# Graph-attention layer of a two-layer graph network: the weighted sum before the projection, one exponential, the mask on GpSimd

## The chip, the cores and the metric

One core of a Trainium2 chip runs the whole program. The metric is the device time of one execution in microseconds (us); the median of three runs of the kernel before is 462.88 us (462.76 to 464.03). Engines are named as in the profile: PE (TensorE matmul) and PEld (its weight loads), DVE (VectorE), ACT (ScalarE), POOL (GpSimd) and SP (the queue that issues all DMAs here).

## The reference

The input is x, 16 graphs of 512 nodes with 128 features, and adj, 16 matrices of 512x512 integers. Two residual blocks follow each other: a gated graph network of three steps, and a graph attention.

```python
h = jnp.maximum(_layernorm(x), 0.0)
x = x + gated_graph_network(h, adj)      # three steps, below
h = jnp.maximum(_layernorm(x), 0.0)
x = x + graph_attention(h, adj)

# one step of the gated network
m = h @ weight[i];  aggr = A^T @ m       # A = (adj != 0)
h = gru_cell(aggr, h)                    # sigmoid, sigmoid, tanh

# graph attention
h = x @ W.T;  f_i = h @ a1;  f_j = h @ a2
e = f_i[:, :, None] + f_j[:, None, :]
e = where(e >= 0, e, 0.2 * e)            # leaky slope
att = softmax(where(adj > 0, e, -9e15), axis=2)
out = att @ h
```

## The kernel before

A graph is kept as four chunks of 128 nodes (C = 4, N = 512, D = 128). The kernel is a software pipeline over iterations i = 0 to 19. In iteration i graph i runs its first gated step (s = 0), graph i-1 the second, graph i-2 the third, graph i-3 its second normalisation (the function names `residual`, `x2_stats`, `turn_result`, and so on, guard it with `on(i, GA)`, GA = 3), and graph i-4 its attention (`on(i, GB)`, GB = 4). Each engine has one written-out list of calls; `full(i)` is the list of a steady iteration, and lists for the first and the last iterations stand before and behind it. Every engine works its list strictly in order, and waits are semaphores inside the called functions. SP loads x and adj two and more graphs ahead and stores the results in its own in-order list.

Products of the gated network are made in float32r from split operands: a value v is stored as v_hi, its rounding, and v_lo = v - v_hi, and three matmuls of 512 columns (`three`, L1245 to L1247) replace one; the neighbour sum needs two per chunk (L1261), since A is exact. So each state passes through an ACT copy (`hT_hi`, `nat_hi`, `agg_hi`) and a DVE or POOL subtraction (`hT_lo`, `nat_lo`, `agg_lo`).

Attention of a graph, in the kernel before:

- POOL makes the normalised h2n (`scale2` L291 and L293, `centre2` L284, `normed2` L300); PE turns it (`turn_normed` L1331), ACT stores h2T, PE multiplies by W and the two attention vectors in float32 (`project` L1347, 130 columns per chunk), ACT stores hp (`values`).
- PE spreads f_j over the partitions (`neighbour_terms` L1360) into PSUM bank G0. DVE adds the mask and takes the row maximum (`scores` L887, reading PSUM and `neg_ring`), and four tiny operations make two biases (`offsets` L898 to L904).
- ACT takes two exponentials per chunk, one for either side of the leaky slope (`exps` L463 and L464), and DVE takes their maximum with the row sum (`probabilities` L911).
- PE turns the probabilities (`turn_prob` L1377), ACT copies them (`turned_prob` L470), PE multiplies them by hp in float32 (`attend` L1392, 16 matmuls of 128 columns, two records each), and DVE scales and adds (`output` L930).

The mask `neg_ring` (0 or -2^53, bf16) and the matrix `A_ring` are made from the raw integers by two DVE operations of 2048 columns (`mask` L769, `adjacency` L763).

Of the kernel before, what the change touches and what calls it, by code (L numbers as in the profile page):

```python
# [20 lines left out]
F32 = mybir.dt.float32  # L21
# [4 lines left out]
ACT = mybir.ActivationFunctionType  # L26

P = 128
# [6 lines left out]
def graph_block(nc, x, adj, inner, outer, out):  # L35
# [32 lines left out]

    def h2T_parts(i, hi=C):

        return i - GA + (1 if not gru_done(i) else 1 if hi < C else 2)

    with ExitStack() as ctx:
# [64 lines left out]
        h2T = sb("h2T", [P, N])  # L138
        hp = sb("hp", [P, RING, C, D + 2])
        g = sb("g", [P, 2, C, N])  # L140
        gmax = sb("gmax", [P, 2, C])
        top = sb("top", [P, C])
        ltop = sb("ltop", [P, C])
        nb1 = sb("nb1", [P, 2, C])
        nb2 = sb("nb2", [P, 2, C])
        e1 = sb("e1", [P, 2, N])
        e2 = sb("e2", [P, 2, N])
        prob = sb("prob", [P, C, N])
        psums = sb("psums", [P, 2, C])
        rsum = sb("rsum", [P, 2, C])  # L150
        probT = sb("probT", [P, C, C, P])
# [17 lines left out]
        wa_made, wa_done = sem("wa_made"), sem("wa_done")  # L169

# [20 lines left out]
        hp_done, g_done, top_done, ltop_done, nb_done = (sem(n) for n in ("hp_done", "g_done", "top_done", "ltop_done", "nb_done"))  # L191
        exp_done, prob_done, prob_turned, probT_done = (sem(n) for n in ("exp_done", "prob_done", "prob_turned", "probT_done"))
        att_mm, rsum_done, out_done = sem("att_mm"), sem("rsum_done"), sem("out_done")
        last_probT_done = sem("last_probT_done")
# [49 lines left out]
        def _(pool):  # L244
# [108 lines left out]
        def _(act):  # L353
# [1306 lines left out]
```

## Time and profile before

| | |
|---|---|
| median of three runs | 462.88 us (462.76 to 464.03) |
| profiled execution, first to last instruction | 461.1 us |
| mean granted TensorE clock in it | 0.998 |
| PE / DVE / ACT / POOL busy | 449.4 / 423.1 / 352.6 / 159.3 us |
| one steady iteration | 26.8 us |

The profiled execution has a span of 461.1 us from its first to its last instruction; a run's time also holds what lies around that span. A matmul record lasts from issue to a modelled end, so consecutive records overlap: the distance from one start to the next is the price of one. DVE and ACT records overlap a little too, for the same reason.

### The profile page before, as it was taken

How to read it: one execution, taken by the hardware profiler on the slowest of the kernel's cores; microseconds unless marked ns; L12 is line 12 of the kernel's file. 1: busy time of each engine (PE TensorE's matmuls, PEld its weight loads, DVE VectorE, ACT ScalarE, POOL GpSimd, SP SyncE). 2: the span in 40 equal slices, each digit the busy share in tenths (PEclk: the TensorE clock that was granted, in tenths of full speed). 3: DMA queues.
4: the chain of work that ended last, by engine and by line, in shares of the span. 5: the costliest groups of instructions: out<-in, count | busy, mean ns of one | idle time of the engine just before them, and what ended most of it. 6: DMA issues, size and time to landing. Idle time of an engine off the chain costs nothing.

```text
span 461.1 us, 8208 instructions
## 1 busy us (share of the span) xinstructions
PE 449.4 (97%) x2612; PEld 382.7 (83%) x2612; DVE 423.1 (92%) x1101; ACT 352.6 (76%) x637; POOL 159.3 (35%) x165
## 2 busy tenths in 40 slices
PE   8999999999999999999999999999999999998985
PEld 7778778898888889888898988889898888887675
DVE  4988889999999999999999999999999999989986
ACT  3565767878879787887978788797978879695882
POOL 3233271262533326253332625333252623041110
PEclk9999999999999999999999999999999999999999
DMA  7320020301203030110303021020202100000001
GB/s 313 115 92 1 4 111 2 114 11 50 80 24 114 25 114 15 49 77 24 114 25 114 23 57 60 24 114 25 114 24 54 62 25 0 25 1 24 2 23 48
DMA packets 7675, 26.43 MB, mean 57 GB/s; under 512 B 848, under 2 KB 1360, under 8 KB 5584
## 3 DMA queue, kind: packets, MB, share of 16 engines
q1 hardware_dynamic: 7632, 25.90, 15.5%
q8 instruction: 22, 0.36, 0.3%
q14 instruction: 21, 0.17, 0.1%
HBM read 21.70 MB, written 4.19 MB: 56 GB/s over the span
## 4 chain that ended last, share of the span: by engine, by line
PE 91%; DVE 5%; ACT 1%; issue 1%; POOL 1%; DMA 1%; DVEq 0%
PE X L1261 19%; PE G L1392 10%; PE G L1377 5%; PE Z L1245 5%; PE R L1245 5%; PE R L1246 5%; PE R L1247 5%; PE Z L1247 5%; PE Z L1246 5%; PE X L1311 3%; PE G L1347 3%; PE HN L1247 2%; PE HN L1245 2%; PE HN L1246 2%; PE IN L1245 2%; PE IN L1247 2%
## 5 line engine op out<-in xcount | busy, mean ns | idle before, releaser
L1261 PE MATMUL X<-A_ring,nat_hi 128*128 128x512 f32 x192 | 76.5, 399 | 0.0
L1261 PE MATMUL X<-A_ring,nat_lo 128*128 128x512 f32 x192 | 75.2, 392 | 0.0
L278 POOL TENSOR_TENSOR hT_lo<-hT,hT_hi 128x512 fp32r<-128x512 f32 x19 | 25.1, 1321 | 116.2 <-ACT hT_hi L388 100.4
L1392 PEld LDWEIGHTS G<-hp,probT 128*128 128x128 f32 x480 | 59.0, 192 | 2.1
L1392 PE MATMUL G<-hp,probT 128*128 128x128 f32 x480 | 60.8, 275 | 0.0
L430 ACT ACTIVATE tz<-Z,bias 128x512 f32<-128x512 f32 x48 | 33.1, 691 | 28.4 <-PE Z L1247 27.1
L291 POOL TENSOR_SCALAR ve<-mv 128x4 f32<-128x4 f32 x16 | 8.8, 551 | 125.0 <-DVE mv L870 125.0
L463 ACT ACTIVATE e<-g,nb 128x512 f32<-128x512 f32 x64 | 46.1, 721 | 4.2 <-DVE nb L904 3.4
L464 ACT ACTIVATE e<-g,nb 128x512 f32<-128x512 f32 x64 | 45.5, 710 | 0.0
L911 DVE SCALAR_TENSOR_TENSOR prob<-e 128x512 f32<-128x512 f32 x64 | 42.9, 672 | 0.9 <-ACT e L464 0.7
L1261 PEld LDWEIGHTS X<-A_ring,nat_hi 128*128 128x128 f32 x192 | 36.1, 188 | 8.4 <-DVE nat_lo L796 0.8
L400 ACT CAST agg_hi<-X 128x512 fp32r<-128x512 f32 x48 | 27.9, 580 | 19.8 <-PE X L1261 19.2
L1261 PEld LDWEIGHTS X<-A_ring,nat_lo 128*128 128x128 f32 x192 | 36.1, 188 | 7.4
L802 DVE TENSOR_TENSOR agg_lo<-X,agg_hi 128x512 fp32r<-128x512 f32 x48 | 33.0, 687 | 9.9 <-ACT agg_hi L400 9.7
L470 ACT COPY probT<-G 128x512 f32<-128x512 f32 x60 | 34.9, 582 | 6.8 <-PE G L1377 6.7
L887 DVE CUSTOM_DVE_ANT_0 g<-G,neg_ring 128x512 f32<-128x512 f32 x60 | 37.7, 684 | 0.2 <-PE G L1355 0.2
L438 ACT ACTIVATE gn<-npre,outer_in 128x512 f32<-128x512 f32 x48 | 34.6, 720 | 3.2 <-DVE npre L821 2.9
L1377 PE MATMUL G<-ident,prob 128*128 128x128 f32 x240 | 36.2, 273 | 0.9 <-DVE prob L911 0.8
L837 DVE SCALAR_TENSOR_TENSOR fresh<-tz,gn 128x512 f32<-128x512 f32 x48 | 33.0, 688 | 4.3 <-ACT gn L438 4.1
L410 ACT ACTIVATE hnb<-HN,bias 128x512 f32<-128x512 f32 x48 | 33.0, 688 | 3.2 <-PE HN L1247 3.2
L829 DVE SCALAR_TENSOR_TENSOR kept<-tz,hT 128x512 f32<-128x512 f32 x48 | 33.8, 705 | 1.6 <-ACT tz L430 1.5
L1377 PEld LDWEIGHTS G<-ident,prob 128*128 128x128 f32 x240 | 28.3, 140 | 8.3 <-DVE prob L911 4.4
(149 smaller groups left out, 1247.9 us busy)
## 6 DMA issues: line engine op xcount, KB each, us to landing
adj_raw<-in_adj SPq DMA_DIRECT2D x16, 1024.0 KB, 4.9
x_ring<-in_x SPq DMA_DIRECT2D x16, 256.0 KB, 2.7
out_x<-out_sb SPq DMA_DIRECT2D x8, 256.0 KB, 2.0
out_x<-inner_in SPq DMA_DIRECT2D x7, 256.0 KB, 2.0
inner_in<-in_inner SPq DMA_DIRECT2D x1, 384.0 KB, 6.0
outer_in<-in_outer SPq DMA_DIRECT2D x1, 325.0 KB, 5.5
out_x<-inner_in SPq DMA_DIRECT2D x4, 64.0 KB, 1.9
```

The costliest lines, as they stand in the source:

```text
L438: act.activation(gn[:], npre[:], ACT.Tanh, bias=vecs[:, 2:3]).then_inc(gn_done, 1)
L463: act.activation(e1[:, c % 2], g[:, k % 2, c], ACT.Exp, bias=nb1[:, k % 2, c:c + 1])
L464: act.activation(e2[:, c % 2], g[:, k % 2, c], ACT.Exp, bias=nb2[:, k % 2, c:c + 1], scale=SLOPE).then_inc(exp_done, 1)
L470: act.copy(probT[:, c], G1[:]).then_inc(probT_done, 1)
L887: dve.tensor_tensor_reduce(out=g[:, k % 2, c], in0=(HN if gru_done(i - 1) else G0)[:], in1=neg_ring[:, k, c], scale=1.0, scalar=-3.0e38, o ...
L911: dve.scalar_tensor_tensor(out=prob[:, c], in0=e1[:, c % 2], scalar=1.0, in1=e2[:, c % 2], op0=ALU.mult, op1=ALU.max, accum_out=psums[:, k ...
L1245: pe.matmul(acc[:], w_lo, v_hi, start=start, stop=False)
L1246: pe.matmul(acc[:], w_hi, v_lo, start=False, stop=False)
L1247: return pe.matmul(acc[:], w_hi, v_hi, start=False, stop=stop)
L1261: mm = pe.matmul(X[:], part[s][:, c], A_ring[:, (k - s) % RING, c], start=(c == 0 and part is nat_hi), stop=(c == C - 1 and part is nat_lo))
L1377: mm = pe.transpose(own[:, j * P:(j + 1) * P], prob[:, c, j * P:(j + 1) * P], ident[:])
L1392: mm = pe.matmul(own[:, c * D:(c + 1) * D], probT[:, c, j], hp[:, (k + 3) % RING, j, 0:D], start=(j == 0), stop=(j == C - 1))
```

## The change

- `attend` becomes two functions. `weighted_sum` forms u = (P h2)^T directly from the normalised h2: three float32r matmuls of 512 columns per chunk of neighbours (h2_hi, h2_lo against probT_hi, probT_lo), 12 in all. `project` then multiplies u by W^T in float32, 4 matmuls of 128 columns. `turn_normed`, the 130-column product and hp go, except for the last two graphs (`by_product`), which keep the old form.
- f_i and f_j no longer come from the product. POOL multiplies h2n by the two rows a1 W and a2 W (`weighted`, 1024 columns), DVE sums along the rows (`terms`).
- The leaky slope is applied first, by ACT (`leaky`, Prelu with f_i as bias, PSUM to SBUF). `scores` then reads that SBUF tile and `neg_ring` and writes back in place (-e + mask, minimum), and one exponential per chunk (`exps`, in place, with the row sum) follows. `offsets` and `probabilities` go.
- The turned probabilities are split: ACT writes probT_hi, DVE probT_lo (`turned_prob_low`). h2n is split by ACT (`normed2_high`) and POOL (`normed2_low`).
- `mask` moves from DVE to POOL, where it stands ahead of `natural_low0` of the same graph and waits for that iteration's `scores`. `centre2` becomes four operations of 128 columns that also take the maximum with 0.
- The lists of calls of all engines are re-ordered. The loops of equal iterations are shorter, and more iterations at the end have lists of their own.

In the diff `mask` to `full` are POOL's, `leaky` and `exps` ACT's, `terms` to `turned_prob_low` DVE's, the last two PE's.

```diff
+            def mask(i, k):
+                if on(i, 0):
+                    pool.wait_ge(adj_loaded[i % 2], i // 2 * 16 + 16)
+                    if on(i, GB):
+                        pool.wait_ge(g_done, (i - (GB - 1)) * C)
+                    pool.tensor_scalar(neg_ring[:, k], adj_raw[:, k % 2], 0.0, NEG, ALU.is_le,
+                                       ALU.mult).then_inc(neg_done, 1)
...
             def centre2(i, k):
-                    pool.tensor_tensor(x2c[:], x2[:, i % 3], mv2[:, :, 0:1].broadcast_to([P, C, D]),
-                                       ALU.subtract).then_inc(x2c_done, 1)
+                    for c in range(C):
+                        centred = pool.tensor_scalar(x2c[:, c], x2[:, i % 3, c], mv2[:, c, 0:1], 0.0, ALU.subtract, ALU.max)
...
+            def weighted(i, k):
+                    pool.tensor_tensor(y[:], h2n[:].rearrange("p c (o d) -> p c o d", o=1).broadcast_to([P, C, 2, D]),
+                                       wa[:].rearrange("p (o t) d -> p o t d", o=1).broadcast_to([P, C, 2, D]),
+                                       ALU.mult).then_inc(y_done, 1)
...
+            def normed2_low(i, k):
+                    pool.wait_ge(h2_hi_done, i - (GA - 1))
+                    pool.tensor_tensor(h2_lo[:, i % 2], h2n[:], h2_hi[:, i % 2].bitcast(F32), ALU.subtract)
...
             def full(i):
+                mask(i - 1, (i - 1) % RING)
                 natural_low0(i - 1, (i - 1) % RING)
                 scale2(i - 1, (i - 1) % RING)
                 centre2(i - 1, (i - 1) % RING)
                 normed2(i - 1, (i - 1) % RING)
+                weighted(i - 1, (i - 1) % RING)
                 norm_scale(i, i % RING)
+                normed2_low(i - 1, (i - 1) % RING)
                 state_low(i - 1, (i - 1) % RING, 1)
...
+            def leaky(i, k, c):
+                    act.activation(e(i)[:, c], (HN if gru_done(i - 1) else G0)[:], ACT.Prelu, bias=fi, alpha=SLOPE)
...
             def exps(i, k, c):
-                    act.activation(e1[:, c % 2], g[:, k % 2, c], ACT.Exp, bias=nb1[:, k % 2, c:c + 1])
-                    act.activation(e2[:, c % 2], g[:, k % 2, c], ACT.Exp, bias=nb2[:, k % 2, c:c + 1], scale=SLOPE)
+                    act.activation(e(i)[:, c], e(i)[:, c], ACT.Exp, bias=nmax[:, k % 2, c:c + 1], scale=-1.0,
+                                   accum_out=psums[:, k % 2, c:c + 1]).then_inc(exp_done, 1)
...
+            def terms(i, k):
+                    dve.tensor_reduce(f[:, i % 2], y[:], AX.X, ALU.add).then_inc(f_done, 1)
...
             def scores(i, k, lo=0, hi=C):
-                        dve.tensor_tensor_reduce(out=g[:, k % 2, c], in0=(HN if gru_done(i - 1) else G0)[:], in1=neg_ring[:, k, c], scale=1.0,
+                        dve.tensor_tensor_reduce(out=e(i)[:, c], in0=e(i)[:, c], in1=neg_ring[:, k, c], scale=-1.0,
...
+            def turned_prob_low(i, k, c):
+                    dve.tensor_tensor(probT_lo[:, :, c * P:(c + 1) * P], (G1, G2)[c % 2][:].rearrange("p (j q) -> p j q", j=C),
+                                      probT_hi[:, :, c * P:(c + 1) * P].bitcast(F32), ALU.subtract)
...
+            def weighted_sum(i, k, lo, hi):
+                    for j in range(lo, hi):
+                        mm = three(G2, h2_hi[:, t, j], h2_lo[:, t, j], probT_hi[:, j], probT_lo[:, j], j == 0, j == C - 1)
...
+            def project(i, k):
+                    for c in range(C):
+                        pe.matmul(G1[:, c * D:(c + 1) * D], uT[:, c * P:(c + 1) * P], wT[:, 0:D], start=True, stop=True)
```

The steady list of DVE after the change, in order: `state_low(i-1, 2)`, `keep`, `before_tanh`, `output`, `renew`, `new_state` of (i-1, 0); `neighbours_low(i, 2)`, `adjacency`, `scores` of four chunks, `natural_low(i, 1)`, `residual`, `keep(i, 2)`, `x2_stats`, `reset(i, 2)`, `x2_mean`, `neighbours_low(i, 1)`, `natural_high0`, `before_tanh(i, 2)`, `turned_prob_low` 0 and 1, `x_stats`, `renew(i, 2)`, `state_low(i, 0)`, `turned_prob_low` 2 and 3, `reset(i, 1)`, `x_mean`, `before_tanh(i, 1)`, `new_state(i, 2)`, `neighbours_low(i, 0)`, `keep`, `renew`, `new_state` of (i, 1), `terms`, `reset(i, 0)`, `natural_low(i, 2)`. In the kernel before, `adjacency` stands in the middle of the list, between `probabilities` 1 and 2.

## Rows read from the trace of the kernel before

**Rows 1.** The page: busy time of the engines; the chain that ended last, by engine.

```profile
PE 449.4 (97%) x2612; PEld 382.7 (83%) x2612; DVE 423.1 (92%) x1101; ACT 352.6 (76%) x637; POOL 159.3 (35%) x165
...
PE 91%; DVE 5%; ACT 1%; issue 1%; POOL 1%; DMA 1%; DVEq 0%
```

**Rows 2.** Windows: start, one steady iteration, end; busy time, clock, DMA.

```profile
0.00:77.19 77.19, 74.48 (x369) 60.56 (x370) 63.01 (x138) 46.85 (x85) 27.91 (x39) 1.00 0.25 95
...
211.38:238.17 26.79, 26.79 (x159) 23.19 (x159) 25.60 (x68) 22.05 (x41) 10.40 (x10) 1.00 0.17 60
...
399.01:461.10 62.09, 53.10 (x349) 44.18 (x347) 53.24 (x167) 42.73 (x76) 9.88 (x10) 0.99 0.06 19
```

**Rows 3.** PE in order of time, inside one iteration: start, length, line, count.

```profile
204.24 0.60 PE L1331 MATMUL G<-ident,h2n 128*128 128x128 f32 x4
204.68 1.06 PE L1392 MATMUL G<-hp,probT 128*128 128x128 f32 x8
...
206.71 1.95 PE L1392 MATMUL G<-hp,probT 128*128 128x128 f32 x16
208.50 0.60 PE L1311 MATMUL X<-ident,hT 128*128 128x128 f32 x4
...
210.32 1.05 PE L1347 MATMUL G<-outer_in,h2T 128*128 128x130 f32 x8
211.13 0.47 PE L1261 MATMUL X<-A_ring,nat_hi 128*128 128x512 f32 x1
211.44 0.39 PE L1261 MATMUL X<-A_ring,nat_lo 128*128 128x512 f32 x1
211.67 0.39 PE L1261 MATMUL X<-A_ring,nat_hi 128*128 128x512 f32 x1
```

**Rows 4.** DVE in order of time: two chunks of `scores`; the mask.

```profile
214.97 0.68 DVE L887 CUSTOM_DVE_ANT_0 g<-G,neg_ring 128x512 f32<-128x512 f32 x1
...
215.58 0.69 DVE L887 CUSTOM_DVE_ANT_0 g<-G,neg_ring 128x512 f32<-128x512 f32 x1
...
233.12 1.22 DVE L769 TENSOR_SCALAR neg_ring<-adj_raw 128x2048 bf16<-128x2048 int32 x1
234.25 0.68 DVE L847 SCALAR_TENSOR_TENSOR hT<-kept,fresh 128x512 f32<-128x512 f32 x1
```

**Rows 5.** ACT and DVE by line: busy, mean ns, idle before.

```profile
L463 ACT ACTIVATE e<-g,nb 128x512 f32<-128x512 f32 x64 | 46.1, 721 | 4.2 <-DVE nb L904 3.4
L388 ACT CAST hT_hi<-hT 128x512 fp32r<-128x512 f32 x27 | 16.8, 621 | 14.0 <-DVE hT L847 14.0
L898 DVE TENSOR_TENSOR top<-hp,gmax 128x4 f32<-128x4 f32 x15 | 2.3, 153 | 0.1
L364 ACT ACT_TABLE_LOAD x1 | 1.3, 1283 | 0.7 <-PEq L1650 0.7
```

**Rows 6.** POOL by line, columns as in rows 5.

```profile
L278 POOL TENSOR_TENSOR hT_lo<-hT,hT_hi 128x512 fp32r<-128x512 f32 x19 | 25.1, 1321 | 116.2 <-ACT hT_hi L388 100.4 <-DVE hT_hi L782 15.8
L284 POOL TENSOR_TENSOR x2c<-x,mv 128x512 f32<-128x512 f32 x14 | 14.5, 1039 | 0.0
```

**Rows 7.** POOL in order of time, at the start: small operations.

```profile
1.16 0.29 POOL L248 TENSOR_SCALAR_AFFINE_SELECT ident<-ident 128x128 f32<-128x128 f32 x1 [0.20 <-POOL ident L245]
4.78 0.19 POOL L257 TENSOR_SCALAR ve<-mv 128x4 f32<-128x4 f32 x1 [3.33 <-DVE mv L750]
```

**Rows 8.** DVE and POOL in order of time, at three places.

```profile
41.45 1.29 POOL L278 TENSOR_TENSOR hT_lo<-hT,hT_hi 128x512 fp32r<-128x512 f32 x1 [6.58 <-ACT hT_hi L388]
42.38 0.91 DVE L829 SCALAR_TENSOR_TENSOR kept<-tz,hT 128x512 f32<-128x512 f32 x1 [0.80 <-ACT tz L430]
...
214.86 1.30 POOL L278 TENSOR_TENSOR hT_lo<-hT,hT_hi 128x512 fp32r<-128x512 f32 x1 [6.02 <-ACT hT_hi L388]
...
412.40 1.04 POOL L300 TENSOR_TENSOR h2n<-x2c,rstd 128x512 f32<-128x512 f32 x1
412.54 1.45 DVE L829 SCALAR_TENSOR_TENSOR kept<-tz,hT 128x512 f32<-128x512 f32 x1
```

More of the change, by code:

```diff
@@ L1100, in _ @@
[L1100 to L1102 removed]
+            x2_mean(4, 0)
+            renew(4, 0, 2)
+            new_state(4, 0, 2)
+            turned_prob_low(4, 0, 0)
+            turned_prob_low(4, 0, 1)
+            reset(4, 0, 1)
+            before_tanh(4, 0, 1)
+            state_low(4, 0, 0)
+            turned_prob_low(4, 0, 2)
+            turned_prob_low(4, 0, 3)
+            keep(4, 0, 1)
+            x_stats(5, 1)
+            x_mean(5, 1)
+            renew(4, 0, 1)
@@ L1103, in _ @@
+            neighbours_low(4, 0, 0)
             new_state(4, 0, 1)
+            terms(4, 0)
             reset(4, 0, 0)
-            output(4, 0)
-            natural_low(4, 0, 2)
-            before_tanh(4, 0, 0)
-            for i in range(5, 15):
+            adjacency(5, 1)
+            before_tanh(4, 0, 0)
+            natural_low(4, 0, 2)
+            keep(4, 0, 0)
+            state_low(4, 0, 2)
+            output(4, 0)
+            renew(4, 0, 0)
+            neighbours_low(5, 1, 2)
+            new_state(4, 0, 0)
@@ new lines, in _ @@
+            scores(5, 1, 0, 2)
+            scores(5, 1, 2, 4)
+            natural_low(5, 1, 1)
+            residual(5, 1)
+            natural_high0(5, 1)
+            x2_stats(5, 1)
+            x2_mean(5, 1)
+            reset(5, 1, 2)
+            before_tanh(5, 1, 2)
+            neighbours_low(5, 1, 1)
+            x_stats(6, 2)
+            keep(5, 1, 2)
+            turned_prob_low(5, 1, 0)
+            turned_prob_low(5, 1, 1)
+            renew(5, 1, 2)
+            state_low(5, 1, 0)
@@ new lines, in _ @@
+            x_mean(6, 2)
+            turned_prob_low(5, 1, 2)
+            turned_prob_low(5, 1, 3)
+            new_state(5, 1, 2)
+            reset(5, 1, 1)
+            before_tanh(5, 1, 1)
+            neighbours_low(5, 1, 0)
+            keep(5, 1, 1)
+            renew(5, 1, 1)
+            new_state(5, 1, 1)
+            terms(5, 1)
+            adjacency(6, 2)
+            reset(5, 1, 0)
+            natural_low(5, 1, 2)
+            before_tanh(5, 1, 0)
+            state_low(5, 1, 2)
@@ new lines, in _ @@
+            output(5, 1)
+            renew(5, 1, 0)
+            keep(5, 1, 0)
+            neighbours_low(6, 2, 2)
+            new_state(5, 1, 0)
+            scores(6, 2, 0, 2)
+            scores(6, 2, 2, 4)
+            natural_low(6, 2, 1)
+            residual(6, 2)
+            reset(6, 2, 2)
+            natural_high0(6, 2)
+            x2_stats(6, 2)
+            keep(6, 2, 2)
+            x2_mean(6, 2)
+            neighbours_low(6, 2, 1)
+            before_tanh(6, 2, 2)
+            turned_prob_low(6, 2, 0)
@@ new lines, in _ @@
+            turned_prob_low(6, 2, 1)
+            renew(6, 2, 2)
+            new_state(6, 2, 2)
+            state_low(6, 2, 0)
+            x_stats(7, 3)
+            turned_prob_low(6, 2, 2)
+            turned_prob_low(6, 2, 3)
+            reset(6, 2, 1)
+            before_tanh(6, 2, 1)
+            keep(6, 2, 1)
+            x_mean(7, 3)
+            renew(6, 2, 1)
+            neighbours_low(6, 2, 0)
+            new_state(6, 2, 1)
+            terms(6, 2)
+            reset(6, 2, 0)
+            natural_low(6, 2, 2)
```

1040 lines of the change are left out of this document (638 added, 402 removed).

## The prediction

> **What bounds the kernel now.** I read the page first, for who is busy and who is on the chain that ended last. PE is busy 449.4 of 461.1 us and holds 91% of the chain; DVE comes next with 423.1 us [rows 1]. The windows then show where: between 77 and 399 us the kernel repeats one iteration twelve times (321.8 us over 12 is 26.8 us), and in each PE is busy from end to end, while DVE has 25.60 of 26.79 us, ACT 22.05 and POOL 10.40 [rows 2]. So a steady iteration is PE's, but DVE stands only 1.2 us behind it: a change that takes more than that from PE hands the bound to DVE. At the end PE works 53.1 of 62.1 us and the chain passes through the attention of the last graphs [rows 2]. The clock is at its upper level (1.00 of 2.4 GHz) in the steady windows, and nothing here lets it fall.
>
> **PE: removed and added.** Prices are distances from start to start [rows 3]. `attend` has two records per matmul; 16 records take 206.71 to 208.50, 1.79 us, so its 32 records cost 3.58 us. `turn_normed` takes 204.24 to 204.68, 0.44 us. The old `project` takes 210.32 to 211.13, 0.81, and the first float32r matmul behind it 0.31 in place of 0.23: 0.89 together. Removed: 4.91 us. Added: 12 float32r matmuls of 512 columns at 0.23 (211.44 to 211.67), 2.75 us, and the new `project`, which is 8 records of the `attend` form, 0.89 us: 3.64. PE's iteration falls by 1.27 us to 25.5. PE alone would give 12 x 1.27 = 15 us.
>
> **DVE: almost a draw.** A 512-column operation costs 0.61 us from start to start (214.97 to 215.58), the mask 1.13 (233.12 to 234.25) [rows 4]. The four `probabilities` go and four `turned_prob_low` of the same size come. `mask` goes, -1.13. `offsets` goes, four operations of about 0.15 [rows 5], -0.6. `terms` adds up 1024 columns; no row shows it; bounds are half the 2048-column mask (0.57) and two 512-column operations (1.22), and I take 1.15, since it reads plain float32 as those do. Sum: 25.6 - 1.13 - 0.6 + 1.15 = 25.0 us, half a microsecond under PE's new 25.5.
>
> **ACT: a draw.** Eight exponentials of 0.72 become four `leaky` and four exponentials, and the h2T and hp copies are replaced by two of 0.62 [rows 5]. About 22 us stays far below both, so the extra queueing on ACT costs nothing as long as an iteration is over 25 us. `leaky` is priced like the exponentials; if Prelu needed a table of its own, two loads of 1.28 [rows 5] an iteration would come, ACT would go to 24.6, and each `scores` would start 1.3 us later.
>
> **POOL: from 10.4 to about 17 us, and what it does to DVE.** This decides. POOL now does large operations for 1.32 (`hT_lo`, `nat_lo0`) and 1.04 us (x2c, h2n) [rows 6], two of each an iteration. Added are `mask`, `weighted` (two operations of 1.04, so 2.0), `normed2_low` (1.3) and a `centre2` in four parts (a 4-column operation takes 0.19 and a 128-column one 0.29 [rows 7]; so 4 x 0.3 to 4 x 0.4). For `mask`, 2048 columns with one input, the nearest rows give 0.1 us per 124 columns [rows 7], 1.8 us in all, from below, and four operations of 1.32, 5.3 us, from above; I take 2.6, nearer to the row that also reads one tensor. POOL itself has room.
>
> But rows 8 show that DVE operations with both inputs in SBUF wait for POOL. `kept` reads tz and hT and normally takes 0.68, as the update of hT does [rows 4]; at 42.38 it took 0.91 and ended 0.55 us after POOL's `hT_lo` did (42.74), and at 412.54 it took 1.45 and again ended 0.55 us after POOL's h2n did (413.44). It streams only when POOL is through. Beside POOL's `hT_lo` at 214.86 the two `scores` are not lengthened (0.68 and 0.69) [rows 4, 8]: their first input is in PSUM. The change makes exactly these read SBUF twice (e and the mask). After it, DVE has 18 such operations an iteration (12 of the gates, 2 `state_low`, 4 `scores`), 11 us, and POOL about 11 us of large operations in place of 4.7.
>
> The Trainium skill, "SBUF — State Buffer", section "Who interferes with whom", states this as an exclusive lock: whichever comes first of a GpSimd instruction that reads SBUF and a DVE instruction with two SBUF inputs has the shared port for its whole length. The rows agree for POOL operations with two inputs; by the page the one-input mask would hold DVE too, which no row shows. If only what the rows show holds, item 2 below goes, and the iteration is 27.8 instead of 29.2.
>
> I walk through DVE's new list with POOL's beside it, from the end of `new_state(i-1, 0)`:
>
> 1. ACT makes hT_hi about 2 us later (three `leaky` stand ahead of it), so POOL's `state_low(i-1, 1)` falls among the `scores`, which before let it pass: 1.2 us.
> 2. `mask` starts when `scores` end. `natural_low` and `residual` read PSUM and run, 1.2 us; then `keep(i, 2)` waits for the rest: 2.6 - 1.2 = 1.4 (0.6 to 4.1). I give the mask the behaviour of the POOL rows that there are.
> 3. `natural_low0` falls beside four operations with at most one SBUF input (2.6 us): nothing. `centre2` and `normed2` (2.4) meet `state_low(i, 0)` and `reset(i, 1)`, with two `turned_prob_low` between: 1.1.
> 4. `weighted` meets `new_state(i, 2)` after two short operations: 0.9.
> 5. `normed2_low` meets `reset(i, 0)`: 0.3.
>
> Sum 4.9. Some of it replaces idle time that DVE has today (1.2 us [rows 2]); I take 0.7 off: 4.2, bounds 1.5 (POOL happens to run beside PSUM readers, as it does today) and 7. DVE's iteration is 25.0 + 4.2 = 29.2 us, 2.4 above today's, and PE waits for it: at `neighbours(i, 1)`, which needs the `natural_low` behind `scores`, and at `turn_prob` 2, which newly waits for `turned_prob_low` and has `neighbours(i, 0)` queued behind it.
>
> **Moved steps.** SP's load of adj waits for POOL's mask now; the loads and stores behind it in SP's list are due more than an iteration later, and the DMA engines are 0.17 busy [rows 2], so this costs nothing; were it late, `x_stats` would be next. The other re-orderings I cost at nothing in the steady part, where the sum of an engine counts and not its order.
>
> **Start and end.** Graph 0 saves `turn_normed` and old `project` on PE (1.3); POOL's first masks may hold DVE for as much. At the end a chunk's way loses `probabilities` and `offsets` (0.6 + 0.6) while `leaky` takes the place of one exponential, for about two graphs on the path. I take -3 together, bounds -7 and +4.
>
> **The sum.** It is made against the profiled execution: 461.1 + 12 x 2.4 - 3 = 486.9. The median of the runs, 462.88, is 1.8 above that span; with it 488.7, so 488.
>
> **Rivals.**
>
> *PE sets the pace* (0.16). POOL's operations all fall beside DVE's PSUM readers, as in today's steady iteration, where no DVE operation of rows 4 is lengthened. For it: DVE has some 12 us an iteration of operations with at most one SBUF input. Against: the order would have to place six large POOL operations, and `adjacency` and `scores` now stand in one block just where `state_low` is due. Time: 461.1 - 15.2 - 3 + 1.8 = 445. It decides as soon as the waits sum to less than 0.5 us.
>
> *Half of it* (0.30): waits of 0.5 to 2 us. The break-even is 26.8 - 25.0 = 1.8 us an iteration. The middle, 1.2, gives 26.2: 461.1 - 7.2 - 3 + 1.8 = 453. Of this case 0.21 is faster, 0.07 within 0.3%, 0.02 slower.
>
> *Table loads for Prelu*: 0.1 within the others; 12 x 1.3 = 16 us on top of whichever holds.
>
> **Numbers.** DVE held up by POOL has 0.54, own range 469 (waits of 2.6 us) to 520 (7 us). The range of all reaches into the half case and leaves out most of the 445 and the longest masks: 449 to 512. This measurement tells from no change what is over 0.3%, 1.4 us. Faster 0.16 + 0.21 = 0.37, same 0.07, slower 0.54 + 0.02 = 0.56.
>
> **What would show it.** A steady iteration of about 29 us in the windows, DVE busy nearly throughout, PE at some 25.5 of it; `scores`, `keep`, `new_state` with means above 0.69 and single ones of 1.5 to 2.5 that end half a microsecond after a POOL operation; `mask` on POOL near 2.6. Wrong if PE is full again with 25.5 an iteration; if `mask` takes 5 us (512 and more); or if ACT shows table loads.

## The result and the profile after

The changed kernel takes 566.47 us (median of 4 runs, 565.44 to 567.17) where the kernel before, on the same chip, takes 463.45 (462.76 to 464.83): a ratio of 1.222, interval 1.219 to 1.224. It is slower by 103 us, four times what the prediction said (488, and at most 512). The profiled span is 565.0 us.

The page's first part (busy time and its share of the span, with the number of instructions) answers to [rows 1]: TensorE falls from 97% to 83%, GpSimd more than doubles.

```profile
PE 470.1 (83%) x2280; PEld 374.7 (66%) x2280; DVE 508.2 (90%) x960; ACT 356.6 (63%) x687; POOL 349.3 (62%) x251
```

The window over five steady iterations answers to the middle row of [rows 2] (columns: stretch, length, busy time of PE, PEld, DVE, ACT, POOL, clock, DMA share, GB/s):

```profile
240.20:404.70 164.50, 137.84 (x672) 109.83 (x672) 159.80 (x297) 110.84 (x214) 113.00 (x81) 0.97 0.14 49
```

An iteration takes 164.5 / 5 = 32.9 us in place of 26.8. VectorE is busy 32.0 of it: it has taken the pace from TensorE. GpSimd has gone from 10.4 to 22.6 us. What GpSimd's operations cost, and which of VectorE's got longer, stands in the groups by line (busy us, mean ns, idle before), which answer to [rows 4, 6]:

```profile
L307 POOL TENSOR_SCALAR neg_ring<-adj_raw 128x2048 bf16<-128x2048 int32 x16 | 115.1, 7200 | 19.4 <-DVE nmax L1102 19.2
L315 POOL TENSOR_SCALAR x2c<-x,mv 128x128 f32<-128x128 f32 x56 | 51.2, 926 | 0.0
L344 POOL TENSOR_TENSOR y<-h2n,wa 128x1024 f32<-128x1024 f32 x14 | 37.2, 2658 | 1.0
...
L1031 DVE SCALAR_TENSOR_TENSOR kept<-tz,hT 128x512 f32<-128x512 f32 x48 | 77.5, 1615 | 2.0 <-ACT tz L517 1.9
L1102 DVE CUSTOM_DVE_ANT_0 e_mid<-e_mid,neg_ring 128x512 f32<-128x512 f32 x56 | 57.2, 1072 | 0.2 <-ACT e_mid L555 0.2
...
L1116 DVE TENSOR_TENSOR probT_lo<-G,probT_hi 128x512 fp32r<-128x512 f32 x56 | 36.0, 680 | 6.3 <-ACT probT_hi L572 6.3
L1004 DVE TENSOR_TENSOR agg_lo<-X,agg_hi 128x512 fp32r<-128x512 f32 x48 | 32.5, 677 | 8.3 <-ACT agg_hi L487 8.2
```

The mask takes 7.2 us where the prediction had 2.6. `kept` and the scores, with two inputs in SBUF, have grown from 0.68 to 1.6 and 1.07; `probT_lo` and `agg_lo`, with one input in PSUM, have not. One iteration in order of time, both engines, shows where:

```profile
338.54 7.09 POOL L307 TENSOR_SCALAR neg_ring<-adj_raw 128x2048 bf16<-128x2048 int32 x1 [1.94 <-DVE nmax L1102]
...
339.51 4.09 DVE L1031 SCALAR_TENSOR_TENSOR kept<-tz,hT 128x512 f32<-128x512 f32 x1
343.52 0.86 DVE L1065 BATCH_NORM_STATS2 st<-x 128x6 f32<-128x128 f32 x4
...
345.75 0.41 DVE L978 CAST nat_hi<-h 128x512 fp32r<-128x512 f32 x1
346.25 1.29 POOL L290 TENSOR_TENSOR nat_lo<-h,nat_hi 128x512 fp32r<-128x512 f32 x1 [0.61 <-DVE nat_hi L978]
...
354.22 2.74 POOL L344 TENSOR_TENSOR y<-h2n,wa 128x1024 f32<-128x1024 f32 x1
355.22 2.29 DVE L1031 SCALAR_TENSOR_TENSOR kept<-tz,hT 128x512 f32<-128x512 f32 x1
...
358.76 1.21 DVE L1093 TENSOR_REDUCE f<-y 128x8 f32<-128x1024 f32 x1
...
359.58 1.29 POOL L352 TENSOR_TENSOR h_lo<-h2n,h_hi 128x512 fp32r<-128x512 f32 x1
359.89 1.54 DVE L1013 SCALAR_TENSOR_TENSOR rv<-tr,hnb 128x512 f32<-128x512 f32 x1
...
367.97 1.32 POOL L299 TENSOR_TENSOR hT_lo<-hT,hT_hi 128x512 fp32r<-128x512 f32 x1 [7.09 <-ACT hT_hi L475]
368.05 1.78 DVE L1102 CUSTOM_DVE_ANT_0 e_mid<-e_mid,neg_ring 128x512 f32<-128x512 f32 x1
...
371.84 7.09 POOL L307 TENSOR_SCALAR neg_ring<-adj_raw 128x2048 bf16<-128x2048 int32 x1 [2.55 <-DVE nmax L1102]
```

Two things are to be seen. `kept` starts a microsecond into the mask and takes 4.09 us, 3.4 more than its 0.68; under the products `y` another one takes 1.6 more, under `hT_lo` a score 1.1 more, under `h_lo` (`normed2_low`) `rv` (`reset`) 0.9 more. Below, the time that an operation takes beyond its usual one is called a hold. And from one mask to the next there is a ring: mask, low part of the sums (`nat_lo`), centring, scaling, `y` (338.54 to 356.96, 18.4 us on GpSimd), then `terms`, which needs `y`, and VectorE's list up to the last score, which releases the next mask (14.9 us): 33.3 us, the whole iteration. Hold and ring are closely matched here: `kept`, held by `y`, and two operations behind it take the first 1.8 us of the 14.9, ahead of `terms`; and GpSimd itself stands idle for 0.61 us behind the mask, until VectorE, held by that mask, has made `nat_hi`.

Where the 104 us of the spans lie can be read at the first step of graph 4 in iteration 4 and of graph 14 in iteration 14 (the 12th and the 42nd of the 48 updates `new_state`): they start at 106.0 and 374.3 us before, at 131.4 and 468.6 after. So +25.4 us in the opening, +68.9 in ten iterations (two of them, at the edges of the steady loop, took 36.1 and 37.2 us), +9.6 behind them.

### The profile page after: what moved, and what is told of

Its sections match the earlier page's. It is cut to its first block and busy times, and to the rows that moved or that the text cites. A ratio compares the mean times of both kernels' runs of the same rounds, so it can differ in the third digit from the quotient of the medians.

```text
span 565.0 us, 7496 instructions
## 1 busy us (share of the span) xinstructions
PE 470.1 (83%) x2280; PEld 374.7 (66%) x2280; DVE 508.2 (90%) x960; ACT 356.6 (63%) x687; POOL 349.3 (62%) x251
## 3 DMA queue, kind: packets, MB, share of 16 engines
q1 hardware_dynamic: 7632, 25.90, 12.8%
## 5 line engine op out<-in xcount | busy, mean ns | idle before, releaser
L307 POOL TENSOR_SCALAR neg_ring<-adj_raw 128x2048 bf16<-128x2048 int32 x16 | 115.1, 7200 | 19.4 <-DVE nmax L1102 19.2
L1031 DVE SCALAR_TENSOR_TENSOR kept<-tz,hT 128x512 f32<-128x512 f32 x48 | 77.5, 1615 | 2.0 <-ACT tz L517 1.9
L487 ACT CAST agg_hi<-X 128x512 fp32r<-128x512 f32 x48 | 28.1, 585 | 51.1 <-PE X L1531 50.5
L1102 DVE CUSTOM_DVE_ANT_0 e_mid<-e_mid,neg_ring 128x512 f32<-128x512 f32 x56 | 57.2, 1072 | 0.2 <-ACT e_mid L555 0.2
L315 POOL TENSOR_SCALAR x2c<-x,mv 128x128 f32<-128x128 f32 x56 | 51.2, 926 | 0.0
L1049 DVE SCALAR_TENSOR_TENSOR hT<-kept,fresh 128x512 f32<-128x512 f32 x48 | 44.7, 932 | 1.1
L562 ACT ACTIVATE e_mid<-e_mid,nmax 128x512 f32<-128x512 f32 x56 | 40.3, 726 | 4.0 <-DVE nmax L1102 4.0
L1013 DVE SCALAR_TENSOR_TENSOR rv<-tr,hnb 128x512 f32<-128x512 f32 x48 | 40.4, 842 | 1.5 <-ACT tr L507 0.8
L1116 DVE TENSOR_TENSOR probT_lo<-G,probT_hi 128x512 fp32r<-128x512 f32 x56 | 36.0, 680 | 6.3 <-ACT probT_hi L572 6.3
L507 ACT ACTIVATE tr<-R,bias 128x512 f32<-128x512 f32 x48 | 33.3, 693 | 13.1 <-PE R L1517 12.7
L344 POOL TENSOR_TENSOR y<-h2n,wa 128x1024 f32<-128x1024 f32 x14 | 37.2, 2658 | 1.0
```

The costliest lines, as they stand in the source:

```text
L307: pool.tensor_scalar(neg_ring[:, k], adj_raw[:, k % 2], 0.0, NEG, ALU.is_le, ALU.mult).then_inc(neg_done, 1)
L315: centred = pool.tensor_scalar(x2c[:, c], x2[:, i % 3, c], mv2[:, c, 0:1], 0.0, ALU.subtract, ALU.max)
L344: pool.tensor_tensor(y[:], h2n[:].rearrange("p c (o d) -> p c o d", o=1).broadcast_to([P, C, 2, D]), wa[:].rearrange("p (o t) d -> p o t d ...
L562: act.activation(e(i)[:, c], e(i)[:, c], ACT.Exp, bias=nmax[:, k % 2, c:c + 1], scale=-1.0, accum_out=psums[:, k % 2, c:c + 1]).then_inc(e ...
L1013: dve.scalar_tensor_tensor(out=rv[:], in0=tr[:], scalar=1.0, in1=hnb[:], op0=ALU.add, op1=ALU.mult).then_inc(rv_done, 1)
L1031: dve.scalar_tensor_tensor(out=kept[:], in0=tz[:], scalar=1.0, in1=hT[s][:], op0=ALU.add, op1=ALU.mult).then_inc(kept_done, 1)
```

## The experiments

Times are medians of four runs; beside each group of kernels the kernel before ran on the same chip, with medians of 462.9 to 464.2. A ratio in this section is to that kernel.

**Prices on GpSimd, alone and beside VectorE.** A kernel of its own, with 17 forms, each alone and then beside 16 operations of VectorE:

```diff
+ lambda: pool.tensor_scalar(neg[:], adj_raw[:], 0.0, NEG, ALU.is_le, ALU.mult),
+ lambda: pool.tensor_scalar(neg[:], adj_raw[:], 0.0, None, ALU.is_le),
+ lambda: pool.memset(neg[:], 0.0),
...
+ dve.scalar_tensor_tensor(out=dout[j][:], in0=d0[:], scalar=1.0, in1=d1[:], op0=ALU.add, op1=ALU.mult)
```

> A kernel of its own that leaves the reference's computation out: 17 forms of GpSimd work, three times each alone, then three times each beside a row of 16 VectorE scalar_tensor_tensor (128x512, both inputs in SBUF). Lock theory: alone, the mask form takes 7.1 us as in the changed kernel; beside it some of the 16 VectorE operations stretch, by about 4.5 us in sum under the mask, and by nearly the whole GpSimd time (1.3 and 2.7 us) under two-input forms; the mask itself does not get longer. Rival (the mask is slow only because VectorE is busy beside it): alone it takes about 2.6 us, beside it 7 us. The int32 input or the bf16 output makes it slow: the float32 forms of 2048 columns take clearly less than 7.1 us. For the centring: if the per-partition operand is what costs 0.93 us, the form with two immediates takes 0.3 to 0.4 us; if it is the price of two operations on GpSimd, it takes 0.9 too.

GpSimd in order of time; the rows x3 are three runs alone, the others one run each beside VectorE:

```profile
8.36 21.42 POOL L63 TENSOR_SCALAR neg<-adj_raw 128x2048 bf16<-128x2048 int32 x3 [0.18 <-POOL adj_f L99]
...
72.85 16.25 POOL L66 TENSOR_SCALAR neg<-adj_raw 128x2048 bf16<-128x2048 int32 x3
...
105.52 21.43 POOL L68 TENSOR_SCALAR neg_f<-adj_f 128x2048 f32<-128x2048 f32 x3
127.02 5.80 POOL L69 CAST neg<-adj_raw 128x2048 bf16<-128x2048 int32 x3
...
193.58 7.39 POOL L63 TENSOR_SCALAR neg<-adj_raw 128x2048 bf16<-128x2048 int32 x1 [6.74 <-DVE dout L130]
207.70 7.39 POOL L63 TENSOR_SCALAR neg<-adj_raw 128x2048 bf16<-128x2048 int32 x1 [6.73 <-DVE dout L130]
...
463.02 1.80 POOL L70 MEMSET neg<- 128x2048 bf16 x1 [9.29 <-DVE dout L130]
472.85 1.80 POOL L70 MEMSET neg<- 128x2048 bf16 x1 [8.02 <-DVE dout L130]
...
524.88 2.23 POOL L72 TENSOR_SCALAR neg<-adj_raw 128x512 bf16<-128x512 int32 x1 [6.73 <-DVE dout L130]
535.12 2.23 POOL L72 TENSOR_SCALAR neg<-adj_raw 128x512 bf16<-128x512 int32 x1 [8.01 <-DVE dout L130]
...
739.80 2.66 POOL L79 TENSOR_TENSOR y<-adj_f 128x1024 f32<-128x1024 f32 x1 [9.31 <-DVE dout L130]
751.78 2.66 POOL L79 TENSOR_TENSOR y<-adj_f 128x1024 f32<-128x1024 f32 x1 [9.31 <-DVE dout L130]
```

Alone the mask takes 21.42 / 3 = 7.1 us: VectorE does not make it slow. Nor do its types, since float32 throughout takes the same (L68). One operation in place of two takes 5.4, a plain cast 1.9. From one group to the next is VectorE's 16 operations and whatever holds them: 9.83 us with a fill, which reads nothing and holds nothing; 14.12 with the mask, a hold of 4.3; 10.24 with a 512-column piece, 0.4; 11.98 with the products, 2.15. The operation held under the mask runs from 0.36 to 5.35 us after the mask's start: GpSimd lets it go with 2.7 us of the mask still to come. On the centring neither suspicion holds: 128 columns take 0.72 us alone with two operations and a per-partition operand, 0.61 with one operation, 0.64 with immediates, so most of it is there in any form; beside VectorE the first becomes 1.5 and the form with immediates 0.94.

**The mask cut to one column; the mask on VectorE; the mask alone moved in the kernel before.**

```diff
- pool.tensor_scalar(neg_ring[:, k], adj_raw[:, k % 2], 0.0, NEG, ALU.is_le, ALU.mult)
+ w = 1 if on(i, GB) else N                      # mask_1col
+ pool.tensor_scalar(neg_ring[:, k, :, 0:w], adj_raw[:, k % 2, :, 0:w], 0.0, NEG, ALU.is_le, ALU.mult)
  (dve) x_mean(i + 1, ...)
+ (dve) mask(i, i % RING)                        # mask_dve, in every list; GpSimd's calls go
  (pool, kernel before) def full(i):
+     mask(i - 1, (i - 1) % RING)                # before_mask_pool; VectorE's goes from its loop
```

> The changed kernel with GpSimd's mask cut to one column of each block from graph 4 on (the masks of these graphs are left out; every wait and count stays). Theory (the mask's 7.1 us hold VectorE): the steady iteration falls from about 32.9 to 28 to 29 us, kept(i,2) from 4.1 to about 0.7 to 1 us, iteration 4 loses some 10 us, and the time falls from 566 to 495 to 515 us. Rival 1 (the order of calls and the new chain leaky, minimum, exponential, turn is what costs): the time stays above 550. Rival 2 (the mask is all): it falls to 450 or less.

> The changed kernel with the mask on VectorE again (1.13 us, after the layer norm's mean), all else as changed. Theory: as with the mask left out, and up to 1.13 us an iteration more: 495 to 530 us. Rival 1 (order and chain): above 550. Rival 2 (the mask is all, and TensorE sets the pace): 440 to 455.

> One part alone on the kernel before: the masks of graphs 5 to 14 move to GpSimd, first in its loop. Theory (lock): each mask takes 7.1 us and adds 2 to 5 us to its iteration although it takes 1.13 us off VectorE: 480 to 510 us, with VectorE operations of two SBUF inputs stretched beside it and the scores not. Rival (a free engine takes the work): 450 to 463 us.

520.99, 529.16 and 534.17 us; ratios to before 1.124 (1.121 to 1.126), 1.141 (1.138 to 1.144), 1.152 (1.150 to 1.155). The first lies above its 495 to 515, the second in its range just below the upper end. The mask costs 45 us of the 103, and alone it makes the kernel before 71 us slower, more than either theory said. There it holds an operation of four columns, the first of `offsets`, that takes 0.15 otherwise [rows 5]:

```profile
346.90 7.10 POOL L309 TENSOR_SCALAR neg_ring<-adj_raw 128x2048 bf16<-128x2048 int32 x1 [1.50 <-DVE gmax L899]
...
347.49 3.94 DVE L910 TENSOR_TENSOR top<-hp,gmax 128x4 f32<-128x4 f32 x1
...
215.70:385.90 170.20, 148.18 (x790) 125.34 (x790) 149.15 (x331) 110.03 (x200) 84.67 (x56) 0.90 0.13 47
```

An iteration takes 34.0 us there (the last line is the window over five of them), 7.2 more than before, though that hold is 3.8. The 7.2 show on TensorE, which set the pace before: it stands idle for 4.4 us an iteration, and it is busy for 29.6 us where it was 26.8, at a granted clock of 0.90 in place of 1.00. With the mask gone or on VectorE the changed kernel still needs 29.9 and 31.1 an iteration, so it was not the mask alone. In the kernel with the mask on VectorE, the products hold `fresh`, TensorE waits 3.06 us for the state behind it, and then comes back at half its clock. The hold, TensorE in order of time, and the clock of that stretch in the windows:

```profile
298.46 2.69 POOL L335 TENSOR_TENSOR y<-h2n,wa 128x1024 f32<-128x1024 f32 x1
...
298.85 2.84 DVE L1030 SCALAR_TENSOR_TENSOR fresh<-tz,gn 128x512 f32<-128x512 f32 x1
...
302.47 0.90 PE L1581 MATMUL X<-ident,hT 128*128 128x128 f32 x4 [3.06 <-DVE hT L1040]
...
303.60 0.63 PE L1516 MATMUL Z<-hT_lo,whh_hi 128*128 128x512 f32 x1
304.03 0.63 PE L1517 MATMUL Z<-hT_hi,whh_hi 128*128 128x512 f32 x1
...
302.40:305.70 3.30, 3.23 (x10) 2.69 (x11) 3.30 (x5) 1.10 (x2) 2.92 (x4) 0.55 0.00 0
```

From 303.60 to 304.03 one matmul takes 0.43 us; at the upper level it is 0.23 [rows 3], so this is the lower level of 1.2 GHz.

**Is it the hold, or is GpSimd late?** Fills in place of the mask, pieces in place of the whole; then, with the mask on VectorE, the products cut, and the layer norm on ScalarE (last two pairs of lines):

```diff
- pool.tensor_scalar(neg_ring[:, k], adj_raw[:, k % 2], 0.0, NEG, ALU.is_le, ALU.mult).then_inc(neg_done, 1)
+ for part in range(4):                           # memset_mask, from graph 4 on
+     pool.memset(neg_ring[:, k], 0.0)
+ for c in range(C):                              # mask_split
+     pool.tensor_scalar(neg_ring[:, k, c], adj_raw[:, k % 2, c], 0.0, NEG, ALU.is_le, ALU.mult)
- pool.tensor_tensor(y[:], h2n[:].rearrange("p c (o d) -> p c o d", o=1).broadcast_to([P, C, 2, D]),
+ pool.tensor_tensor(y[:, :, :, 0:1], h2n[:, :, 0:1].rearrange("p c (o d) -> p c o d", o=1).broadcast_to([P, C, 2, 1]),
...
- pool.tensor_scalar(x2c[:, c], x2[:, i % 3, c], mv2[:, c, 0:1], 0.0, ALU.subtract, ALU.max)
+ act.activation(h2n[:, c], x2[:, i % 3, c], ACT.Relu, bias=off2[:, c:c + 1], scale=rstd2[:, c:c + 1])
```

> The changed kernel with GpSimd's mask from graph 4 on replaced by four fills of the whole tile in a row (1.8 us each as measured alone, so about 7.5 us of GpSimd as the mask takes, with nothing read from SBUF; the masks of these graphs are left out). Theory (the mask holds VectorE's operations): the fills hold nothing, as they held nothing in the run of prices, and the time is near that with the one-column mask: 515 to 535 us, kept(i,2) near 0.7 us. Rival (the mask's 7 us make GpSimd late, and what stands behind it on GpSimd, the low part of the state, the centring and the products, is what costs): 555 to 570 us, as changed.

> The changed kernel with GpSimd's mask in four pieces of 512 columns (2.2 us each beside VectorE in the run of prices, where an operation beside one was held 0.4 us, against 4.3 us beside the whole mask). Theory: kept(i,2) falls from 4.1 to 1.1 to 1.5 us, some other operations gain 0.4 us each, and the time falls to 525 to 550 us though GpSimd works 1 to 2 us longer an iteration. Rival (GpSimd's lateness): 566 us or more.

> With the mask on VectorE (529 us), the product h2.w on GpSimd is cut to one of 128 columns (the terms are then wrong and left so). Theory (the next hold in line is that of the product: fresh(i,1) 2.84 us there, then TensorE waits 3.06 us and runs at half its clock for some 2 us): fresh(i,1) at 0.7 us, 2 to 4 us an iteration: 485 to 508 us. Rival (VectorE's own work is the bound, 26 us and the rest): 520 to 530 us.

> With the mask on VectorE, the second layer norm's centring (5.0 us an iteration on GpSimd beside VectorE) and scaling (1.2 us) move to ScalarE as four operations of scale, offset and rectifier (0.41 us each, by the first layer norm's row), and VectorE's order has the mask and the low part of the sums where the product then runs. Theory (GpSimd's long chain puts its two-input operations beside VectorE's): the product starts 2 to 4 us earlier, its hold falls on operations with one SBUF input, and the time falls from 529 to 490 to 515 us. Rival (ScalarE becomes late by 1.64 us, or VectorE's work sets the pace): 520 us or more.

556.78, 564.40, 493.19 and 532.51 us (532.43 without the fourth kernel's longest run, 537.33, which is the one that its trace shows). The first two went against the theory that the mask's hold is what costs: the fills hold no `kept`, the pieces hold little, and nearly nothing is won. The rows of the kernel with pieces say why:

```profile
305.72 7.60 POOL L308 TENSOR_SCALAR neg_ring<-adj_raw 128x512 bf16<-128x512 int32 x4 [2.55 <-DVE nmax L1103]
...
322.17 2.40 POOL L345 TENSOR_TENSOR y<-h2n,wa 128x1024 f32<-128x1024 f32 x1
...
324.60 1.22 DVE L1094 TENSOR_REDUCE f<-y 128x8 f32<-128x1024 f32 x1 [3.44 <-POOL y L345]
```

VectorE, no longer held, comes to `terms` early and waits 3.44 us for the products: the ring through GpSimd takes 32 us with or without the hold. With the fills the delay falls on other operations: the products `y` hold the update ahead of `terms` there (2.71 us in place of 0.68 at 350.82, shown in the last rows of this document), so that VectorE comes to `terms` 0.5 us after `y` has ended, at 353.46. The products, cut in the kernel with the mask on VectorE, give 36 us (529.16 to 493.19): as expected. Centring and scaling on ScalarE gave nothing (532.5 for 529.2): `hnb` runs behind them on ScalarE (327.09 to 327.77 in one iteration), VectorE stands idle for 1.3 us until `rv(i, 1)`, which needs it, can start (327.86), and the products then hold that operation by 1.7 us. The time is the rival's (520 or more), and a late ScalarE, one of its two causes, is what that iteration shows; it was not tested by itself.

**Cutting the ring, with and without the hold; the products on VectorE; the opening.**

```diff
  (pool) def full(i):
-     mask(i - 1, (i - 1) % RING)
...
      normed2_low(i - 1, (i - 1) % RING)
+     mask(i - 1, (i - 1) % RING)                 # mask_late; mask_late_split also in four pieces
      state_low(i - 1, (i - 1) % RING, 1)
- dve.tensor_reduce(f[:, i % 2], y[:], AX.X, ALU.add).then_inc(f_done, 1)          # late_split_ydve
+ dve.tensor_tensor_reduce(out=y[:, c, t], in0=h2n[:, c], in1=wa[:, t], scale=1.0, scalar=0.0, op0=ALU.mult,
+                          op1=ALU.add, accum_out=f[:, i % 2, c, t:t + 1]).then_inc(f_done, 1)
```

> The changed kernel with one call moved: the mask stands behind the low part of the normalised values on GpSimd (in the 7 us in which GpSimd waits there) and not first in its round; nothing is left out. The fills took as long as the mask and pieces of it did not help, so a second theory stands beside the hold. Loop theory: scores, mask, centring, scaling, products (18.4 us on GpSimd), terms and the rest of VectorE's row up to the next scores (14.9 us) are one closed loop of 33.3 us; with the mask out of it VectorE's work and the holds that are left set the pace. Loop with holds: 24.2 us of work and 4 us of holds by the other operations and 2 to 4.3 us by the mask at its new place, 30.5 to 32.5 an iteration: 525 to 550 us. Holds alone: 555 to 566 us. Loop alone (holds cost nothing): 28 an iteration, 500 to 515 us.

> As the kernel with the mask late, and the mask in four pieces of 512 columns, each of which holds an operation by 0.4 us at most. Loop with holds: 24.2 us of work, 4 to 4.5 of holds, 0.5 idle, 29 to 30 an iteration: 512 to 530 us, near the 521 us with the one-column mask. Loop alone: no better than the whole mask late. Holds alone: 564 us as with the pieces at the old place, which had the same pieces.

> As the kernel before it, and the products h2.w leave GpSimd: VectorE makes them and their sums in eight operations of 128 columns (0.28 us each by the rows of its output operations, 2.2 us) in place of the terms' reduction (1.2 us). Sum by VectorE's work and holds: 24.2 - 1.2 + 2.2 + 2 to 2.5 of holds, 27.4 to 28.2 an iteration: 485 to 505 us. If the products' hold cost nothing (they end before the terms need them): 30.5, slower than the kernel before it by 10 us.

> With the mask on VectorE (529 us), the calls up to graph 2 (TensorE 67, ScalarE 55, VectorE 56, GpSimd 15 calls) in the order of the kernel before. The state of graph 0 after the third layer's step of iteration 4 is done 18 us later in that kernel than before. Theory (the new order of the opening costs it): the opening gives back 6 to 12 us, and the time falls to 515 to 523 us. Rival (the opening is late from what GpSimd does from iteration 3 on): 527 to 531 us.

| mask | whole | four pieces |
|---|---|---|
| first in GpSimd's round | 566.5 us | 564.4 us |
| late, in GpSimd's idle time | 571.5 us | 539.8 us |

This table is the answer for the mask. Cutting the ring alone is 5 us slower, cutting the hold alone 2 us faster, both together 27 us faster: each hides the other. With the mask late and whole, `kept` is held for 4.3 us, where it was 3.4 with the mask first:

```profile
360.58 7.53 POOL L307 TENSOR_SCALAR neg_ring<-adj_raw 128x2048 bf16<-128x2048 int32 x1
361.08 4.98 DVE L1031 SCALAR_TENSOR_TENSOR kept<-tz,hT 128x512 f32<-128x512 f32 x1
```

Late and in pieces it came out above the 512 to 530 expected: the four pieces take 8.9 us there, `hT_lo` stands behind them, and TensorE waits 1.9 us for it. The products on VectorE gave 517.12 us, 23 below that kernel, where the rival had 10 above it, but above its own 485 to 505: holds of 4.1 us were left where I had 2 to 2.5. The opening in the old order (529.95) decided nothing: GpSimd's calls were moved with it, and TensorE waited 3.5 us for one of them.

**Does work plus holds account for the iteration?** Last, the holds were taken out one after the other; the third kernel is that with the products cut, with the opening's calls on TensorE, ScalarE and VectorE in the order of before.

```diff
+ act.activation(neg_ring[:, k], adj_raw[:, k % 2], ACT.Identity, bias=low[:, 0:1], scale=-NEG)  # mask_act_ydve
  (dve) scores(i, i % RING, 0, 2)
+ (dve) state_low(i - 1, (i - 1) % RING, 1)       # act_ydve_lows; GpSimd's calls go
  (dve) scores(i, i % RING, 2, 4)
...
  (dve) natural_low(i, i % RING, 2)
+ (dve) normed2_low(i, i % RING)
```

> The changed kernel with the mask on ScalarE (one pass of 2048 columns with a scale of 2^53 and an offset of -2^53 into the same tile, about 1.8 us by four times its 512-column rows, in the 2.4 us in which it waits before the second tanh) and the products h2.w on VectorE (eight operations). Account of work and holds: VectorE's work 24.8, holds 1.1 (scores, by the low part of the state) + 1.1 (by the low part of the normalised values) + 0.3 = 2.5, idle 0.2: 27.4 to 27.8 an iteration, 482 to 497 us. If the order of the calls or TensorE's clock cost something by themselves: 29 or more an iteration, 505 us or more.

> As the kernel before it, and from iteration 7 to 13 VectorE makes the low part of the second state and that of the normalised values itself (0.6 us each between neighbours), which as GpSimd's operations of 1.3 us held it by 1.1 us each. Account: 24.8 + 1.2 + 0.3, 26.3 to 27 an iteration in these rounds, 3 to 7 us off the kernel before it: 477 to 492 us. If a hold is no more than work moved (the operation held would have waited anyway): the same or up to 8 us slower.

> The kernel with the mask on VectorE and one column of the products (493 us; the terms are left wrong), with the opening's calls of TensorE, ScalarE and VectorE up to graph 2 in the order of the kernel before, and GpSimd's as they were. If the order of the opening costs its 7.5 us up to the third layer of graph 0: that falls to 2 to 4 us and the time to 484 to 489 us. If it is given back in iteration 3 (GpSimd's centring and small operations late): 491 to 494 us.

495.81, 487.61 and 489.66 us: the first two as the account had them, the third between its two cases. The two operations of 1.3 us that went back from GpSimd to VectorE made the kernel 8 us faster, though VectorE now does them: their 0.6 us each costs less than the 1.1 us by which each held it. Five steady iterations of that kernel in the windows:

```profile
208.50:343.30 134.80, 131.06 (x672) 106.28 (x672) 134.28 (x382) 119.67 (x222) 50.46 (x60) 1.00 0.16 59
```

26.96 us an iteration, 0.16 above the kernel before; VectorE is busy 26.9 of it, GpSimd 10.1 as before.

The account over iterations 8 to 12 of each kernel, in us an iteration. Work is what VectorE's operations take unhindered (for each kind of operation, the 10th percentile of the steps from the end of one operation to the end of the next; where a kind is held in every iteration, as `nat_hi` under the fills and `hT_lo` with the mask in pieces, its step in the changed kernel); hold is what they take beyond it, idle is the rest.

| kernel | iteration | work | hold | idle | GpSimd busy |
|---|---|---|---|---|---|
| before | 26.8 | 24.7 | 0.9 | 1.2 | 10.4 |
| changed | 32.9 | 24.2 | 7.8 | 0.9 | 22.6 |
| mask as fills | 32.3 | 24.3 | 7.6 | 0.5 | 22.7 |
| mask in pieces | 32.1 | 24.3 | 3.9 | 3.9 | 23.1 |
| mask late | 34.2 | 24.2 | 9.2 | 0.7 | 23.3 |
| mask late, in pieces | 30.8 | 24.2 | 4.6 | 2.0 | 24.8 |
| mask of one column | 29.9 | 24.2 | 4.9 | 0.7 | 15.9 |
| mask on VectorE | 31.1 | 25.4 | 4.8 | 0.8 | 16.8 |
| the same, products cut | 28.1 | 25.4 | 2.6 | 0.1 | 14.7 |
| mask in pieces, products on VectorE | 29.0 | 24.8 | 4.1 | 0.1 | 21.1 |
| mask on ScalarE, products on VectorE | 28.0 | 24.8 | 3.1 | 0.1 | 12.8 |
| the same, two low parts on VectorE | 27.0 | 26.0 | 0.9 | 0.1 | 10.1 |

No version beats the kernel before: the best one nearly has its steady pace, and its 25 us more lie in the opening (13.0 by the update of iteration 4), in the ten iterations behind that, mostly at the edges of the loop (8.4), and at the end (3.6). What makes them up is only partly known (below).

## Why the prediction was wrong

The direction was right, and so was the first half of the mechanism: VectorE sets the pace, and GpSimd holds it. The size was not right, and the second half, a ring of the same length, was missing. Of the 78 us by which the time was missed, 44 lie in the steady part and 34 at the start and the end. A steady iteration was to take 29.2 us and took 32.9: 0.8 less for VectorE's work, 3.6 more for holds, 0.9 more for idle time. The prediction's own sign of being wrong, a mask of 5 us or more, came true.

- **VectorE takes the bound** as TensorE's iteration gets shorter: right. TensorE's own 25.5 us was not tested, since it set the pace in no version of the changed kernel.
- **VectorE's work** of 25.0 us: measured 24.2. The 25.6 that it started from had 0.9 us of holds in it (the account's row of before). `terms` at 1.15: measured 1.13 from start to start (358.76 to 359.89).
- **ScalarE a draw, no table loads**: right. 110.84 / 5 = 22.2 us an iteration, one table load in the whole run.
- **Operations with two inputs in SBUF wait for GpSimd**, those with one in PSUM do not (`probT_lo` 0.68, `agg_lo` 0.68 us): right. The Trainium skill, "SBUF — State Buffer", section "Who interferes with whom", has an operation of GpSimd with one input hold VectorE too, which no row of before showed; the 4.3 us under the mask agree. It says that the holder keeps the ports for its whole length; here the mask let go 4.7 us into its 7.4, so the measurement decides.
- **The step that failed is the price of GpSimd's new operations, the mask's first.** I took 2.6 us, bounds 1.8 and 5.3; alone it takes 7.1. The lower bound came from the slope between two small operations of other kinds, the upper from two-input operations, which I took to be dearer than one input; but two arithmetic steps on one input (3.5 ns a column), and even one such step (2.6 ns), cost more than one step on two inputs (2.3 ns). `centre2`, priced at 4 x 0.3 to 0.4 from the same small rows, takes 3.7 us in sum, the products 2.7 for 2.0. GpSimd has 22.6 us for 17.
- **The walk**, against the iteration shown: `hT_lo` in the scores, 1.2 predicted, 1.1 measured. The mask on `keep(i, 2)`, 1.4 predicted, 3.4 measured. `centre2` and `normed2`, 1.1 predicted, held nothing. The products 0.9, measured 1.6 on `keep(i, 1)`. `normed2_low` on `reset(i, 0)`, 0.3, measured 0.9. That is 7.0; over five iterations the holds are 7.8 each, where the prediction had 4.9, 4.2 after its deduction for idle time, and an upper bound of 7.
- **"POOL itself has room"** was wrong in kind, the second step that failed. Its busy time has room, its place does not: with the mask first in its round, GpSimd stands in a ring with `terms` and the scores, and the ring alone sets 32 us. That is why taking the hold out did not help. The prediction summed engines and did not look for a ring that passes through two of them.
- **The clock**, "nothing here lets it fall", was wrong: it was granted at 0.97 in the five iterations shown and at 0.952 over the execution, where it had been 0.998. In the steady part VectorE, which sets the pace there, stands idle for only 0.9 us an iteration, so little of the time can come through TensorE; at the start and the end what the clock cost was not separated.
- **Start and end**, -3 predicted, is the third: +25 and +10. The new order of calls there, and the holds beyond 1.3 us, were put at nothing. In the opening, by the first step of graph 4 in iteration 4: 131.4 us as changed, 124.2 with the mask on VectorE, 118.6 with the products cut as well, 114.9 with the old order of the opening, 106.0 before. So 7.2 us go with the mask, 5.6 with the products, 3.7 with the order, and 8.9 were not separated. In the end, the last mask holds a score for 4.3 us (4.98 in place of 0.68 at 520.09); the other 5 were not separated.
- **The rivals** in which the holds stay under 2 us an iteration had 0.46 between them and would have needed GpSimd operations half as long.

The sum again with what was measured: 461.1 + 12 x 6.1 + 31 = 565, of which the steady part is 73 us (28.8 predicted); the 31 is what that leaves of 103.9. At the two updates 25 + 10 were read, since ten iterations lie between them and not twelve, two of them long ones.

## What to carry to other kernels

Measure an operation on the engine that it is to move to, in its own shape, before moving it: 1.13 us on VectorE became 7.1 on GpSimd. A GpSimd operation beside a VectorE that reads SBUF twice cost VectorE 1.1 us of its 1.3, 2.15 of 2.66 and 4.3 of 7.4, so two of 1.3 us were cheaper done on VectorE. Look also for rings that pass through two engines' lists; a sum for each engine alone does not show them. Where taking one suspect out changes nothing, look for a second one of the same length behind it, and take out both.

## What was not expected of the hardware

- An operation of four columns with two inputs in SBUF took 3.94 us under the mask, where it takes 0.15 otherwise: a small operation was held as a large one is. It ended 4.5 us after the mask's start; the 512-column one in the run of prices was let go at about 4.7.
- The hold is not proportional to the holder: 4.3 us for 2048 columns (7.4 us), 0.4 for 512 (2.2 us). It ended 2.7 us ahead of the mask's end. A plain cast of the same tile, which takes 2.22 us, held for 1.7 us (11.52 from one group to the next, in place of 9.83), and the operation held ended 0.54 us after the cast did, so there the hold lasted to the end:

```profile
439.99 2.22 POOL L69 CAST neg<-adj_raw 128x2048 bf16<-128x2048 int32 x1 [9.30 <-DVE dout L130]
451.51 2.22 POOL L69 CAST neg<-adj_raw 128x2048 bf16<-128x2048 int32 x1 [9.30 <-DVE dout L130]
```

- Fills on GpSimd, which read nothing, held no operation with two inputs, but did hold a copy of VectorE's from SBUF to SBUF (0.42 us, 512 columns) for 1.5 us in each iteration:

```profile
334.75 7.55 POOL L310 MEMSET neg_ring<- 128x2048 bf16 x4 [1.90 <-DVE nmax L1108]
...
338.67 1.89 DVE L984 CAST nat_hi<-h 128x512 fp32r<-128x512 f32 x1
...
350.32 2.67 POOL L350 TENSOR_TENSOR y<-h2n,wa 128x1024 f32<-128x1024 f32 x1
350.82 2.71 DVE L1055 SCALAR_TENSOR_TENSOR hT<-kept,fresh 128x512 f32<-128x512 f32 x1
```

- After a wait of 3.06 us TensorE's clock was granted at 0.55 over the next 3.3 us (1.00 in a stretch ahead of the wait, 296.4 to 299.4), so a wait cost it more than its length.
